# A searched stage order for the tower, earlier first operands, and register loads by pairs

**Profiler page.** How to read it: one execution, slowest core, us unless ns; L and a number is a source line. 1 busy time by engine, 2 the same in 40 slices (tenths; PEclk the granted TensorE clock), 3 DMA queues, 4 the chain that set the end, 5 groups by cost and what they waited for, 6 DMA issues and landing times.

```text
span 1748.1 us, 51562 instructions
## 1 busy us (share of the span) xinstructions
PE 1625.0 (93%) x17554; PEld 1439.7 (82%) x17554; DVE 1316.3 (75%) x4649; ACT 1125.2 (64%) x4626; POOL 1064.6 (61%) x1313
## 2 busy tenths in 40 slices
PE   3899999999999999999999999999749999999997
PEld 2688888888888888888888888888649888988986
DVE  1688888888888888888888888888655655555553
ACT  1687888888888888888888888888522222222221
POOL 2356676666666666667666666666425655655655
PEclk9999999999999999999999999999969999999999
DMA  7000000000000010000000000000023434434443
GB/s 266 8 11 20 25 25 21 25 23 23 22 26 23 20 27 23 20 25 25 20 26 23 22 22 26 23 20 25 22 64 58 69 59 64 65 60 61 63 62 40
DMA packets 63817, 67.91 MB, mean 39 GB/s; under 512 B 9857, under 2 KB 59522, under 8 KB 63362
## 3 DMA queue, kind: packets, MB, share of 16 engines
q0 software_dynamic: 28800, 32.85, 11.5%
q1 hardware_dynamic: 34242, 32.05, 6.1%
q10 hardware_dynamic: 576, 0.41, 0.1%
HBM read 30.02 MB, written 35.27 MB: 37 GB/s over the span
## 4 chain that ended last, share of the span: by engine, by line
POOL 29%; PE 24%; issue 19%; DMA 12%; DVE 10%; DVEq 3%; ACT 1%; POOLq 1%; SPq 1%; ACTq 0%
DMA regions<-xs,slot 8%; PE ps L901 6%; POOL h_ring L508 5%; PE ps L881 5%; POOL xs L540 4%; POOL regions L550 4%; POOL xg L483 3%; PE ps L888 3%; DVEq L399 3%; DMA out<-prob,dest 2%; POOL sd L504 2%; POOL sd L511 2%; POOL kb_lo L523 2%; POOL h_ring L495 2%; POOL x L490 2%
## 5 line engine op out<-in xcount | busy, mean ns | idle before, releaser
L943 ACT ACTIVATE prob<-ps,nmax 128x128 f32<-128x128 f32 x1536 | 542.9, 386 | 37.5 <-DVE nmax L1144 36.8
L943 ACT ACTIVATION_READ_ACCUMULATOR prob<-ps,nmax 128x1 f32 x1536 | 347.1, 226 | 0.0
L675 PE MATMUL ps<-id_sb,prob 128*128 128x128 f32 x1536 | 239.6, 281 | 28.9 <-DVE y L1172 14.0
L1071 ACT ACTIVATE prob<-ps 128x512 f32<-128x512 f32 x102 | 60.8, 596 | 299.5 <-PE ps L888 299.5
L605 POOL DMA_INDIRECT out<-prob,dest x136 | 219.3, 1613 | 43.8 <-issue 22.6
L1144 DVE TENSOR_REDUCE nmax<-ps 128x4 f32<-128x512 f32 (+1 forms) x256 | 235.9, 947 | 13.0 <-PE ps L662 13.0
L675 PEld LDWEIGHTS ps<-id_sb,prob 128*128 128x128 f32 x1536 | 175.8, 143 | 69.5 <-issue 26.4
L1155 DVE TENSOR_TENSOR prob<-prob,rsum 128x1024 f32<-128x1024 f32 x128 | 171.1, 1337 | 2.2
L603 POOL TENSOR_TENSOR ptick_sb<-half_sb 128x1 f32<-128x1 f32 x136 | 64.8, 476 | 156.3 <-DVE prob L1504 85.1
L934 ACT ACTIVATE prob2T<-ps 128x512 f32<-128x512 f32 x192 | 115.2, 601 | 59.6 <-PE ps L675 59.6
L881 PE MATMUL ps<-prob,w_now 128*128 128x128 f32 x1088 | 135.9, 279 | 18.6 <-DVE w_now L1488 18.6
(11 more groups left out here) (235 smaller groups left out, 4898.9 us busy)
## 6 DMA issues: line engine op xcount, KB each, us to landing
xr<-regions SPq DMA_DIRECT2D x136, 100.5 KB, 2.0
m_sb<-in_m SPq DMA_DIRECT2D x2, 3072.0 KB, 15.5
out<-h_ring SPq DMA_DIRECT2D x64, 96.0 KB, 1.7
out<-prob,dest POOLq DMA_INDIRECT x136, 3.5
regions<-xs,slot POOLq DMA_INDIRECT x128, 2.6
w_sb<-in_w SPq DMA_DIRECT2D x2, 576.0 KB
xg<-in_emb,idx_sb POOLq DMA_INDIRECT x64, 3.4
regions<-zero_rows SPq DMA_DIRECT2D x1, 804.0 KB, 5.1
```

The source lines that it names most:

```text
L675: mm = pe_.transpose(dst[:, n * P:(n + 1) * P], src[:, 4 * part + n, :], id_sb[:])
L943: e = act.activation(dst[:, h, :], bank[:, n * P:(n + 1) * P], ACT.Exp, bias=nm[:, h:h + 1], accum_out=ls[:, h:h + 1])
```

**Timings so far.**

| what | before |
|---|---|
| time, median of 3 runs (lowest to highest) | 1763.27 us (1762.0 to 1764.53) |
| the profiled execution, its time / its span | 1749.88 us / 1748.1 us |
| busy PE / PE weight load | 1625.0 us (93%) / 1439.7 us (82%) |
| busy DVE / ACT / POOL | 1316.3 / 1125.2 / 1064.6 us (75 / 64 / 61%) |
| PE busy from 600 to 1000 us, in the tower | 391.82 of 400 us |
| PE busy from 1280 to 1330 us, around the table, and its mean granted clock | 33.23 of 50 us, 0.77 |

**Reference program.**

```python
x = emb[tokens] + pos                                   # (64, 128, 192)
q, k, v = heads(x @ wq + bq), heads(x @ wk + bk), heads(x @ wv + bv)   # 12 heads of 16
h1 = layer_norm(x + softmax(q k^T / 4) v @ wo + bo)
h = layer_norm(h1 + relu(h1 @ w1 + b1) @ w2 + b2)
n = _layernorm(h); Q, K = n Wq^T, n Wk^T by heads; A = softmax(beta * Q K^T)
h = h + (A^T-sum of Q with Wk) + (A-sum of K with Wq)
n = _layernorm(h); probs = softmax(n @ router_w.T)      # 8 experts
top2, idx = top_k(probs, 2); share = top2 / (0.91 + 0.1 * probs.sum(0))[idx], made to sum to 1
out = h + sum over the two chosen experts of share * (silu(n @ w1[e].T) @ w2[e].T)
```

**Change tried.**

- Tower: the lists of stages of all five engines are replaced, with their skews; the PSUM banks are given out anew; many semaphores whose order now follows from others are dropped. The gathered embedding rows get two buffers in place of one, the rows to be scattered three in place of two, and VectorE's wait for the scatters goes.
- Start: the position table and the identity have a count of their own and are loaded ahead of the other constants, the late weights come directly behind them, ahead of the zero rows; the first embedding and the first transpose wait for the first count alone. ScalarE waits no longer for constants and zero rows, and runs one small exponential at once.
- Between the parts: TensorE does 20 products of the identity with itself once table step 9 is reached.
- Experts: the registers are read two slots at a time, in the pair's turn, not eight, ten or sixteen at the head of a group; the table of earlier counts is read for one value for each slot.

Core of the diff (TensorE's list stands for the five; the banks, dropped semaphores and changed waits of the other stages are left out):

```diff
-        CONSTS = [(id_sb[:], ident), (mask_sb[:], hmask), (betas_sb[:], betas), (bqk_sb[:], bqk), (pe_sb[:], pe),
-                  (counts_sb[:], counts), (hid[:, 0, :], tri), (wqkv_sb[:], w_qkv), (rows_sb[:], rows)]
+        FIRST = [(pe_sb[:], pe), (id_sb[:], ident)]
+        CONSTS = [(wqkv_sb[:], w_qkv), (bqk_sb[:], bqk), (mask_sb[:], hmask), (betas_sb[:], betas),
+                  (counts_sb[:], counts), (hid[:, 0, :], tri), (rows_sb[:], rows)]
...
+            for dst, src in FIRST:
+                sp.dma_start(dst, src).then_inc(first_in, 16)
             for dst, src in CONSTS:
                 sp.dma_start(dst, src).then_inc(consts_in, 16)
+            for dst, src in LATE:
+                sp.dma_start(dst, src).then_inc(late_in, 16)
...
             def load_group(g):
-                first = numbers(sp, mybir.EngineType.SP, first_tab, g, VB, 0, E * R + (SPARE - 1) * P)
-                for n in range(VB):
-                    load_rows(g, n, first[n])
+                for n in range(0, VB, 2):
+                    first = numbers(mybir.EngineType.SP, first_tab, g, n, 2, 0, E * R + (SPARE - 1) * P)
+                    load_rows(g, n, first[0])
+                    load_rows(g, n + 1, first[1])
...
             def gather(t):
-                if t > 0:
-                    pool.wait_ge(res_ready, t)
-                pool.indirect_dma_start(xg[:], None, emb, bass.IndirectOffsetOnAxis(ap=idx_sb[:, t:t + 1], axis=0)
+                if t > 1:
+                    pool.wait_ge(res_ready, t - 1)
+                pool.indirect_dma_start(xg[:, t % 2, :], None, emb, bass.IndirectOffsetOnAxis(ap=idx_sb[:, t:t + 1], axis=0)
                                         ).then_inc(rows_in, 16)
...
             def body(i):
                 if i == 1:
                     pe_.wait_ge(late_in, 16 * len(LATE))
-                at(i, 0, xT)
-                at(i, 6, lg)
+                at(i, 5, p2T0)
+                at(i, 4, qk2_full)
+                if i > 0:
+                    at(i, 0, xT)
+                at(i, 6, x2nT)
                 at(i, 4, qk2_rest)
                 at(i, 5, a)
+                at(i, 1, pT1)
+                at(i, 6, lg)
+                at(i, 1, pT0)
                 at(i, 4, s2)
                 at(i, 2, h1T)
+                at(i, 5, u)
                 at(i, 0, qkv_full)
-                at(i, 5, u)
+                at(i, 1, pT2)
+                at(i, 2, ff1_full)
+                at(i, 4, p2T2)
+                at(i, 6, rank)
                 at(i, 0, qkv_rest)
-                at(i, 1, pT0)
-                at(i, 2, ff1_full)
-                at(i, 1, pT1)
+                at(i, 1, o)
                 at(i, 2, ff1_rest)
                 at(i, 0, s)
-                at(i, 1, o)
+                at(i, 3, xnT)
+                at(i, 1, yy)
                 at(i, 4, tok)
                 at(i, 2, ff2)
-                at(i, 1, yy)
                 at(i, 4, p2T1)
-                at(i, 6, rank)
-                at(i, 3, xnT)
-                at(i, 4, p2T0)
-                at(i, 5, x2nT)
-                at(i, 4, p2T2)
-                at(i, 0, pT2)
-                at(i, 3, qk2_full)
...
+            pe_.wait_ge(table_step, 9)
+            for n in range(KEEP):
+                pe_.matmul(ps[:, 7, 0:P], id_sb[:], id_sb[:], start=True, stop=True)
...
         def _(act):
-            act.wait_ge(consts_in, 16 * len(CONSTS))
-            act.wait_ge(zeros_ready, 3)
-            act.wait_ge(spare_out, 16 * (1 + U))
+            act.wait_ge(setup, 1)
+            act.activation(warm_sb[:], half_sb[:], ACT.Exp)
...
             def x2n(t):
                 dve.wait_ge(rt_ready[3], t + 1)
-                if t > 1:
-                    dve.wait_ge(scattered, 16 * K * (t - 1))
...
+                if n == 0 and not (isinstance(g, int) and g == 0):
+                    e[:] = numbers(mybir.EngineType.DVE, expert_tab, g, 0, 2, 0, E - 1)
                 second_weights(g, n, e[n])
...
-                if n + 3 < len(e):
+                if not isinstance(g, int) or VB * g + n + 3 < SLOTS:
+                    e += numbers(mybir.EngineType.DVE, expert_tab, g, n + 2, 2, 0, E - 1)
                     shifted_by(lambda g, k: first_weights(g, k, e[n + 2]), g, n, -2)
                     shifted_by(lambda g, k: first_weights(g, k, e[n + 3]), g, n + 1, -2)
...
             def expert_group(g):
-                e = numbers(dve, mybir.EngineType.DVE, expert_tab, g, VB + 2, 0, E - 1)
```

More of the change, by code:

```diff
@@ L42 @@
 VB = 8
+KEEP = 20
 SKEW = 8
 RING = 16
+XB = 3
 def tower_kernel(nc, tok, emb, pe, ident, hmask, w_qkv, bqk, rows, wo, w1, b1, w2, wa, betas, wqk,
@@ L103, in tower_kernel @@
         idx_sb = sb("idx_sb", [P, T], U32)
-        xg = sb("xg", [P, D])
+        xg = sb("xg", [P, 2, D])
         x = sb("x", [P, D])
@@ L160, in tower_kernel @@
         rt = [sb(f"rt{i}", [P, 1]) for i in range(4)]
+        warm_sb = sb("warm_sb", [P, 1])
         imp = sb("imp", [P, E])
@@ L191, in tower_kernel @@
         ps = ctx.enter_context(nc.psum_tensor("ps", [P, 8, 512], F32))
[L192 to L213, removed]
+        SA = [ps[:, 0, :], ps[:, 1, :], ps[:, 5, 0:2 * P], ps[:, 6, 0:2 * P]]
+        SA_AB = ps[:, 0:2:1, :]
+        SA_CD = ps[:, 5:7:1, 0:2 * P]
+        SB = [ps[:, 0, :], ps[:, 1, :], ps[:, 2, 0:2 * P], ps[:, 3, 0:2 * P]]
+        SB_AB = ps[:, 0:2:1, :]
+        SB_CD = ps[:, 2:4:1, 0:2 * P]
+        XT = ps[:, 3, 0:2 * P]
+        QA = ps[:, 6, 0:2 * P]
+        KB = ps[:, 5, 0:P + D]
+        PT0 = ps[:, 4, :]
+        PT1 = ps[:, 6, :]
+        PT2 = ps[:, 7, :]
+        OO = ps[:, 7, 0:2 * P]
+        YY = ps[:, 7, 0:D]
+        H1T = ps[:, 7, 0:2 * P]
+        FA = ps[:, 2, 0:3 * P]
+        FB = ps[:, 3, 0:3 * P]
+        ZZ = ps[:, 2, 0:D]
+        XNT = ps[:, 4, 0:2 * P]
+        QA2 = ps[:, 2, 0:2 * P]
+        KB2 = ps[:, 0, 0:P]
+        TOK = ps[:, 3, 0:3 * P]
         P2T0 = ps[:, 7, :]
         P2T1 = ps[:, 4, :]
[L216 to L222, removed]
+        P2T2 = ps[:, 1, :]
+        AA = ps[:, 7, 0:NG * P]
+        UU = ps[:, 4, 0:D]
+        X2T = ps[:, 1, 0:2 * P]
+        LG = ps[:, 5, 0:E]
+        RANK = ps[:, 4, 0:E]
+        COUNT = ps[:, 4, E:2 * E]
         IMP = ps[:, 0, 0:E]
         tok_in = sem("tok_in")
+        first_in = sem("first_in")
         consts_in = sem("consts_in")
@@ L393, in shifted_by, with numbers @@
                 stage(g, n)
-        def numbers(eng, kind, table, g, count, low, high):
-            if isinstance(g, int):
-                count = min(count, table.shape[1] // (SLOTS // VB) * (SLOTS // VB - g))
+        def numbers(kind, table, g, n, count, low, high):
             return nc.values_load_multi_w_load_instructions(
-                table[0:1, bass.ds(table.shape[1] // (SLOTS // VB) * g, count)], engines=(kind,), min_val=low, max_val=high)[1]
+                table[0:1, bass.ds(VB * g + n, count)], engines=(kind,), min_val=low, max_val=high)[1]
         def at(i, skew, stage):
@@ L562, in _ @@
             pool.memset(zero_rows[:], 0.0).then_inc(setup, 1)
+            pool.wait_ge(first_in, 16 * len(FIRST))
+            embed(0)
             pool.wait_ge(setup, 8)
@@ L571, in body @@
             def body(i):
+                at(i, 4, eps2)
+                at(i, 4, pow2)
                 if i > 0:
                     at(i, 0, gather)
[L574 to L579, removed]
                 at(i, 8, sc0)
+                if i > 0:
+                    at(i, 0, embed)
                 at(i, 6, eps3)
                 at(i, 6, pow3)
-                at(i, 1, norm2)
[L584 to L588, removed]
+                at(i, 2, pow0)
+                at(i, 3, pow1)
+                at(i, 4, spr20)
+                at(i, 0, res)
+                at(i, 7, ids)
+                at(i, 1, norm2)
+                at(i, 2, h1b)
+                at(i, 7, sc1)
+                at(i, 4, norq2)
             pool.wait_ge(zeros_ready, 3)
@@ L608, in add_group @@
             def add_group(g):
[L609 to L612, removed]
+                for n in range(0, VB, 2):
+                    counts = numbers(mybir.EngineType.Pool, earlier_tab, g, n, 2, 16, 8 * SLOTS)
+                    add_results(g, n, counts[0])
+                    add_results(g, n + 1, counts[1])
             pool.wait_ge(h2_out, 16 * T)
@@ L639, in qkv_full @@
                 if t > 0:
-                    pe_.wait_ge(v_ready, t)
-                if t > 4:
-                    pe_.wait_ge(aT_ready, t - 4)
+                    pe_.wait_ge(pT1_ready, t)
+                if t > 5:
+                    pe_.wait_ge(lg_ready, t - 5)
                 lo, hi = xT_sb[:, 0:P], xT_sb[:, P:2 * P]
@@ L667, in s @@
             def s(t):
-                pe_.wait_ge(kbd_lo_ready, t + 1)
-                if t > 0:
-                    pe_.wait_ge(pT0_ready, t)
+                pe_.wait_ge(v_ready, t + 1)
+                if t > 3:
+                    pe_.wait_ge(p2T2_ready, t - 3)
```

(108 more changed lines are left out.)

147 lines of the change are left out of this document (57 added, 90 removed).

**Predicted.** TensorE was taken to set the pace in both long parts, with its standstills to be won: start 8, tower 9, table 5, experts 20, together 42 us off 1763, so 1721 us, between 1702 and 1748 us.

**Outcome.** The edit saved 3.2% of the run time.

| | before | after |
|---|---|---|
| time, median (lowest to highest) | 1762.63 us (1759.52 to 1764.53, 4 runs) | 1704.38 us (1703.15 to 1704.75, 4 runs) |
| ratio, 95% interval | | 0.9677 (0.9658 to 0.9695) |
| the profiled execution, its span | 1748.1 us | 1702.3 us |
| busy PE / DVE / ACT / POOL | 1625.0 / 1316.3 / 1125.2 / 1064.6 us | 1605.3 / 1360.4 / 1115.6 / 951.7 us |

The kernel is 58 us faster by its timed runs, but only 45.8 us by its two traces. The missing 12.5 us are on the side of before: its profiled execution took 1749.88 us, its timed runs 1759.52 to 1764.53 us. After, profile and timed runs agree.

A forecast was written before the change was run, and what follows sets the result against it.

The forecast's parts named there:

- The expert part: Experts: a group's head holds VectorE 4.16 us; reading by pairs saves 1.3 us at each of 16 heads, 20 us.
- The slack named for VectorE: Experts: reading by pairs costs VectorE perhaps 0.8 us a pair, where it has over 2 us of slack.
- The tower: Tower, 72 steps: a searched order sparing VectorE and GpSimd collisions gets about a third of some 30 us, 9 us.
- hidden behind TensorE: Tower: VectorE's dropped wait for the scatters was covered by TensorE's work and is worth nothing alone.
- TensorE's wait for y: Tower: the one engine wait reaching TensorE, 24.6 us over 53 steps, 0.46 us a step, the most besides short issue gaps.
- The sum taken from 1763 us: Whole kernel: 8 + 9 + 5 + 20 = 42 us, taken from 1763 us, gives 1721 us.
- The start: Start: first projections some 10 us earlier, part lost as the second tile's gather shares DMA with zero rows; 8 us.
- The table: Table to first slot: two registers instead of ten give 3 us, identity products may save 2 us more; 5 us.
- The way to the other side: Tower: a chain ahead of TensorE makes steps 19.5 us, costing 50 us, about 1780 us; chance of slower 0.09.

**Why the prediction was right, and where it missed.**

**The main cause.** The kernel went from 1762.63 to 1704.38 us for three reasons, none of which is the searched order. The register loads by pairs, put alone into the kernel before, gave 23 us by their ratio (0.9871); VectorE's wait for the scatters taken away, with a third buffer, gave 13 us (0.9926); the new start gave 12 us (0.9933). These three with the identity products and the old order took 1698.55 us and, in a second set of runs, 1699.14 us; the changed kernel beside the latter took 1703.73 us. The searched order, with its banks and second gather buffer, costs some 5 us. The three parts make 48 us and the products 1 us more, where all but the order gave 51 us by its ratio (0.9711) in the same set. The 58 us were measured on another chip, where the timed runs of the kernel before were slower, at 1759.52 to 1764.53 us; on the chip of the single parts its medians were 1751.65 and 1757.83 us.

**The forecast: 1721 us, between 1702 and 1748 us, faster.** The time, 1704.38 us, lies in the range, near its lower end. The direction was right; 42 us were forecast, 58 measured. In the two traces the gain is 45.8 us, close to the 42, but the term for the tower is close for another reason than the one given, as told below.

**The expert part, forecast as 20 us from the heads of groups, where VectorE reads ten registers and TensorE waits for it.** Right in mechanism and nearly in size. The heads took 7.52 us in place of 6.07. The trace after has 21.4 us less from the second to the last pair; the rest of the change was not needed for it, as with the loads by pairs alone that stretch is 401.21 us, and 401.17 us in the changed kernel. Fifteen intervals were long, not sixteen, at 1.46 us each, not 1.3. The slack named for VectorE was there: loads in the pair's turn did not delay TensorE.

**The tower, forecast as 9 us from the order, with the dropped wait of VectorE for the scatters "hidden behind TensorE" and "worth nothing alone".** This step failed. The sum of the tower was nearly right in the traces (12.7 us with the drain), and that is luck: the order gave only the 2 us of the drain, and the other 10.7 us come of the wait, which the forecast put at nothing. The wait was hidden in most steps only. In 11 of the 58 before, the scatter landed so late that the write of xs, the rows to be scattered, met GpSimd's second product, took up to 1.25 us in place of 0.38, and the step took 19.75 us in place of 18.78. The mean wait for the scatter, 1.2 us, said nothing of this; the shortest and longest duration of the operation behind it (374 and 1248 ns) did. With the wait gone and nothing else changed, no such step was left, and the kernel took 1737.08 us where the kernel before took 1751.65 us beside it.

**TensorE's wait for y (the sum behind the first attention) as the tower's reserve, 0.46 us a step.** Wrong as a reserve. (Over 72 steps it makes 33 us, where the forecast had some 30.) The new order removed it and got a wait for h of 51.3 us in 54 steps; the old order kept y's (22.9 us in 53 steps, in the kernel with the third scatter buffer alone) and has the same step, 18.75 us against 18.78 us. So a wait for one semaphore was no sum that this reordering got back; what holds the step at 18.75 us in both orders was not found.

**The sum taken from 1763 us.** The terms came from a trace of 1749.88 us and were taken from a median of 1763 us. The 12.8 us between that trace and the timed runs (median 1762.63 us) have no term in the forecast, but 12.5 us of the measured gain are just this: the timed runs after stand at their own profile's time. That the timed runs of the kernel before contain more long steps than the profiled one would fit it, but no trace of such a run exists. The spread speaks for it in part: with the wait alone removed, six runs lie within 6 us (1735.12 to 1741.43 us), where the kernel before spread over 13 us in 15 runs beside them; but all parts without the order, which has no such wait, still spread over nearly 8 us in six runs (1697.27 to 1705.04 us), and with the loads by pairs alone, wait kept, three of four runs lie within 1.2 us and at the profile's time. So this step is inferred and stays open.

**The start, forecast as 8 us, some 10 us less a loss to the second tile's gather.** Nearly right in size. ScalarE's first copy came at 12.75 us in place of 24.15. In the changed kernel the first tile's second-attention sum came 7.2 us earlier than in the kernel before. With the new start alone it came 9.7 us earlier than in two kernels with the old start on the same chip (89.00 against 98.69 and 98.66 us), and there the changed kernel, at 94.01 us, is only 4.7 us ahead of them. The second tile still waited for its gather beside the zero rows (6.05 us after, 6.33 before). What was not foreseen is that the new order gives several microseconds back: 7.5 us at that sum, beside all parts but the order on one chip.

**The table, forecast as 5 us: 3 from fewer registers, 2 from the identity products.** 3.3 us: 2.1 us of registers by the kernel with the loads by pairs alone (20.20 us from table to second pair, 22.34 before), and 1.15 us of identity products. VectorE's copy of the first weights came 2.8 us earlier, but SyncE's first load only 1.2 us, and TensorE needs both.

**The way to the other side, 1780 us by a longer step.** It did not come. The new order did put a wait for VectorE's h ahead of TensorE, but the common step stayed at 18.78 us.

**What to carry to other kernels.**

Where an engine is released by a DMA just before it meets another engine's work, look at the spread of the operation's duration and of the steps, not at means; here one more buffer was worth 13 us and a new order nothing. A profiled run well under the timed ones, as before (1749.88 against 1762.63 us), is a reason to look, but its absence clears nothing: two kernels with the same wait had a profiled run at their median. Reads of registers in a block at the head of a loop body stopped an engine that had slack elsewhere; in pairs, where that slack was, they cost nothing that the pace shows (6.07 us a pair). When a change has many parts, run it without its most elaborate one: here the searched order looked like the heart of the change and cost 5 us.

**What the runs showed of the hardware.**

- An operation of VectorE from SBUF to SBUF (128x192 f32, a tensor_scalar) takes 0.38 us alone. In the kernel with the third scatter buffer alone it took 1.10 us in 58 of 64 executions, where it starts 0.06 us after a product of GpSimd that takes 1.03 us; it then ends 0.13 us after that product. The Trainium skill's page "SBUF — State Buffer", section "Who interferes with whom", says that such an operation in a two-port mode and GpSimd's share a port pair, and that the one issued second blocks until the first is done. That trace agrees with the order of issue and with the end; whether the operation ran in such a mode no run here shows. By the recorded starts it is less simple in the three traces that keep the wait for the scatters: in all 29 long steps (of 58 in each) the write started at most 0.136 us ahead of GpSimd's second product or behind it, and in 20 of them it was ahead and was still the one held up; in all other steps but the first two it started 0.140 us ahead or more, took at most 0.58 us, and the product took up to 1.14 us in place of 1.03.
- Such a collision is not a cost by itself. The kernel with it in every step has the even step of 18.75 us; the one that met the later product only in some steps lost 1 us in each of these. The changed kernel has 104 us less of GpSimd's busy time in 1000 (567.9 against 672.15 us with all parts but the order) and won nothing in its steps.
- Two values read into registers held VectorE for 1.56 us, ten for 4.30 us, both from the table being done: about 0.34 us for each further value, an estimate by the difference, (4.30 - 1.56) / 8.
